# Expert weights as the standing operand, expert channels on partitions, in a vision tower with a mixture of experts

### What is the reference?

```python
def gate(x, gate_w, gate_b):
    scores = jax.nn.softmax(jnp.einsum('td,ed->te', x, gate_w).astype(jnp.float32), axis=-1)
    original_scores = scores
    s = scores + gate_b
    ...
    _, idx = jax.lax.top_k(s, K)                 # K = 2, of the 2 best of 4 groups
    w = jnp.take_along_axis(original_scores, idx, axis=1) * ROUTE_SCALE
    return (w.astype(x.dtype), idx)

def swiglu(h):
    xg = jnp.minimum(h[..., ::2], LIMIT)         # LIMIT = 7, ALPHA = 1.702
    xl = jnp.clip(h[..., 1::2], -LIMIT, LIMIT)
    return xg * jax.nn.sigmoid(ALPHA * xg) * (xl + 1.0)

h1 = jnp.einsum('td,edh->teh', x, W1) + B1       # E = 8, D = 192, H = 2 * 96
h3 = jnp.einsum('td,edh->teh', x, W3) + B3
per_expert = jnp.einsum('tei,eid->ted', swiglu(h1 * h3), W2) + B2
out = jnp.einsum('ted,te->td', per_expert, combine) + shared_ffn(...)
h = _layernorm(h + out)
```

### Which lines change?

Tokens now run through and the weights stand. The nine experts' 96 channels are laid out in seven chunks of 128 partitions (experts 7 and 8 fill the last 32 rows of chunks 0 to 5; chunk 6 has 96), and each chunk has four roles: even and odd channels of h1 and of h3. A block is 384 tokens; there are six. For each block, chunk and role, five passes of 384 columns fill one bank. Each pair of banks (h1 and h3 of one parity) is a unit, and three units of banks rotate. The result stands with channels on partitions, so it feeds the second product without a transpose. Biases are now added by ScalarE and VectorE as scalars of the partition (loaded by 13 small DMAs), where they were two extra rows of the fifth pass; the rest parts of the high channels cover 128 rows rather than 66. A token's share is now a row and not a scalar: the shares are turned by TensorE, copied, written to DRAM and read back by DMA broadcast over the partitions, and GpSimd multiplies them in. Staging copies, transposes of `g` and their copies go away. The loop over blocks is unrolled, and the gate's steps are placed between chunks of blocks 0 and 1.

```diff
@@ -33,9 +33,12 @@
...
+GC = CH = 7
+BLOCK, SUBW = 3, 32
+BLOCKS, BW = TILES // BLOCK, BLOCK * 128
+KROWS = [128] * (CH - 1) + [HID]
+OROWS = [128] * (CH - 1) + [HID + NE]
+TURNS = {(0, 4): ((0, 6),), (1, 4): ((6, 14), (14, 18))}
...
+        w_hi = sb("w_hi", [128, CH, 4, 128], F32R)
+        w_lo = sb("w_lo", [128, CH, 4, 128], F32R)
+        wt_hi = sb("wt_hi", [128, CH, 4, 128], F32R)
+        wt_lo = sb("wt_lo", [128, CH, 4, 128], F32R)
...
+        def of_expert(t, e):
+            if e < CH:
+                return t[:, e, :, 0:HID]
+            c = (e - CH) * GRP
+            return t[:, c:c + GRP, :, HID:128].rearrange("p s r i -> p r s i")
...
+        h3 = sb("h3", [128, 3, BW])
+        prod = sb("prod", [128, 2, BW])
+        xg = sb("xg", [128, 2, BW])
...
+        share_end = sb("share_end", [HID, 2, BW])
+        share = [t.rearrange("p (c n) -> p c n", n=BW) for t in (res_low, res_high)]
...
+            for e in range(NE):
+                row = w13_rest[e // GRP, D1:D1 + 1, e % GRP, :]
+                if e < CH:
+                    sp.dma_start(bias_sb[0:HID, e, :], row.rearrange("o (r i) -> i (o r)", i=HID),
+                                 allow_slow_non_contiguous=True).then_inc(s_bias_in, 16)
...
+            for dst, c, first, n in W2_PARTS:
+                p = first % 128
+                sp.dma_start(w2_sb[dst:dst + n, c, :], w2[p:p + n, first // 128, :]).then_inc(s_w2b, 16)
...
+            def rows_to_dram(first, last):
+                own = slice(first * 128, last * 128)
+                sp.dma_start(comb_dram[:, own], comb_rows[:, own]).then_inc(s_rowd, 16)
+            def shares(b):
+                par, own = b % 2, slice(b * BW, (b + 1) * BW)
+                if b >= 2:
+                    sp.wait_ge(s_g, (b - 1) * CH)
+                sp.dma_start(share[par][0:HID], comb_dram[0:CH - 1, own].unsqueeze(0)
+                             .to_broadcast([HID, CH - 1, BW])).then_inc(s_share[par], 16)
+                sp.dma_start(share_end[:, par, :], comb_dram[CH - 1:CH, own]
+                             .to_broadcast([HID, BW])).then_inc(s_share[par], 16)
+                sp.dma_start(share[par][HID:128, 0:GRP], comb_dram[CH:CH + 1, own].unsqueeze(0)
+                             .to_broadcast([SUBW, GRP, BW])).then_inc(s_share[par], 16)
+            def bias_rows(b):
+                par, own = b % 2, slice(b * BW, (b + 1) * BW)
+                if b >= 2:
+                    sp.wait_ge(s_op, (b - 1) * BLOCK)
+                sp.dma_start(g[HID:HID + NE, par, CH - 1, :], comb_rows[:, own]).then_inc(s_grow[par], 16)
...
+            sp.wait_ge(s_ones, 1)
+            sp.wait_ge(s_rowc, 1)
+            rows_to_dram(0, FIRST)
+            for b in range(2):
+                bias_rows(b)
+            sp.wait_ge(s_rowd, 16)
+            for b in range(2):
+                shares(b)
+            for b in range(1, BLOCKS + 1):
+                for j in range(BLOCK):
+                    if j == BLOCK - 1 and b + 1 < BLOCKS:
+                        if b == 1:
+                            sp.wait_ge(s_rowc, 3)
+                            rows_to_dram(FIRST, TILES)
+                            sp.wait_ge(s_rowd, 32)
+                        shares(b + 1)
+                    store((b - 1) * BLOCK + j)
+                if b + 1 < BLOCKS:
+                    bias_rows(b + 1)
...
+            def free_slot(owner):
+                if owner and owner[0] == "unit":
+                    pe.wait_ge(s_prod, owner[1] + 1)
+                if owner and owner[0] == "turn":
+                    pe.wait_ge(s_rowc, owner[1] + 1)
+            def hidden(b, c, own):
+                slot, owner = SLOTS[b, c, own]
+                free_slot(owner)
+                cols, n = slice(b * BW, (b + 1) * BW), KROWS[c]
+                for role, bank_of in ((own, 2 * slot), (2 + own, 2 * slot + 1)):
+                    for i, (w, x) in enumerate(((w_hi, h_hi), (w_lo, h_hi), (w_hi, h_lo), (wt_hi, h_tail),
+                                            (wt_lo, h_tail))):
+                        mm = nc.tensor.matmul(psum[0:n, bank_of, 0:BW], w[:, c, role, 0:n], x[:, cols],
                                               start=(i == 0), stop=(i == 4))
                 mm.then_inc(s_hid, 1)
...
+            def combine_turned(first, last):
+                slot, owner, n = SLOTS[first]
+                free_slot(owner)
+                pe.wait_ge(s_comb, 1 if first == 0 else 2)
+                for i, t in enumerate(range(first, last)):
+                    mm = nc.tensor.transpose(psum[0:EXPERTS, 2 * slot + i // 4, i % 4 * 128:(i % 4 + 1) * 128],
+                                             comb[:, t, :], id_sb[:, :])
+                mm.then_inc(s_turn, 1)
...
+                    if j == 0 and c in (0, CH - 2, CH - 1):
+                        pe.wait_ge(s_g, b * CH + (c + 1 if c else CH - 2))
+                    if j == 0 and c == CH - 1:
+                        pe.wait_ge(s_grow[b % 2], 16 * (b // 2 + 1))
+                    n = OROWS[c]
+                    mm = nc.tensor.matmul(psum[:, out_bank(t), 0:D], g[0:n, b % 2, c, j * 128:(j + 1) * 128],
+                                          w2_sb[0:n, c, :], start=False, stop=(c == CH - 1), skip_group_check=True)
+                if last == CH:
+                    mm.then_inc(s_op, 1)
+            pe.wait_ge(s_wlo, GRPS * PIECES)
+            for b in range(BLOCKS):
+                for c in range(CH):
+                    for own in range(2):
+                        hidden(b, c, own)
+                    for first, last in TURNS.get((b, c), ()):
+                        combine_turned(first, last)
+                    if b == 1 and c == 1:
+                        pe.wait_ge(s_w2b, 16 * len(W2_PARTS))
+                    if b and c % 2:
+                        residual((b - 1) * BLOCK + c // 2)
+                        experts_out((b - 1) * BLOCK + c // 2, 0, CH)
+            tail = range(TILES - BLOCK, TILES)
+            for t in tail:
+                residual(t)
+                experts_out(t, 0, CH - 1)
+            for t in tail:
+                experts_out(t, CH - 1, CH)
...
+            def own_h3(b, c, own):
+                k, n = (b * CH + c) * 2 + own, KROWS[c]
+                act.wait_ge(s_hid, k + 1)
+                fn(h3[0:n, k % 3, :], psum[0:n, 2 * SLOTS[b, c, own][0] + 1, 0:BW], ACT.Identity, s_h3,
+                   bias=bias_sb[0:n, c, 2 + own:3 + own])
...
+            act.wait_ge(s_bias_in, 16 * (CH + 2 * GRP))
+            for b in range(BLOCKS):
+                for c in range(CH):
+                    for own in range(2):
+                        own_h3(b, c, own)
+                    if b == 0 and c == 0:
+                        act.wait_ge(s_gs, 2)
+                        nc.scalar.activation(prob[:, :, :], score[:, :, :], ACT.Exp).then_inc(s_gx, 1)
+                    own_sigmoid(b, c)
+                    for first, last in TURNS.get((b, c), ()):
+                        rows_copied(first, last)
...
+            def expert_rests(e, low, tail):
+                nc.gpsimd.tensor_tensor(of_expert(w_lo, e), raw_expert(low, e), of_expert(w_hi, e).bitcast(F32),
+                                        ALU.subtract).then_inc(s_wlo, 1)
+                nc.gpsimd.tensor_tensor(of_expert(wt_lo, e), raw_expert(tail, e), of_expert(wt_hi, e).bitcast(F32),
+                                        ALU.subtract).then_inc(s_wlo, 1)
...
+            octet(OCTS - 2, 0, True, {6: (3,), 7: (4,)})
+            octet(OCTS - 1, 1, False, {0: (5,), 4: (6,), 5: (7,), 6: (8,)})
...
+            def shared_out(b, c):
+                k, n, par = b * CH + c, KROWS[c], b % 2
+                pool.wait_ge(s_g1, k + 1)
+                if c == 0:
+                    pool.wait_ge(s_share[par], 48 * (b // 2 + 1))
+                part = share[par][0:n, c, :] if c < CH - 1 else share_end[:, par, :]
+                nc.gpsimd.tensor_tensor(g[0:n, par, c, :], g[0:n, par, c, :], part, ALU.mult).then_inc(s_g, 1)
...
+            pool.wait_ge(s_gl, PAIRS)
+            for par in range(2):
+                nc.gpsimd.memset(share[par][HID:128, GRP:2 * GRP], 1.0).then_inc(s_ones, 1)
+            pool.wait_ge(s_ones, 3)
+            for b in range(BLOCKS):
+                for c in range(CH):
+                    shared_out(b, c)
+                    if b and c % 2:
+                        out_rstd((b - 1) * BLOCK + c // 2)
+            for t in range(TILES - BLOCK, TILES):
+                out_rstd(t)
...
+                V.tensor_tensor(comb[:, ts, :], keep8[:, ts, :], prob[:, ts, :], ALU.mult).then_inc(s_comb, 1)
+            def product(b, c, own):
+                k, n = (b * CH + c) * 2 + own, KROWS[c]
                 dve.wait_ge(s_h3, k + 1)
...
+                V.scalar_tensor_tensor(out=prod[0:n, own, :], in0=psum[0:n, 2 * SLOTS[b, c, own][0], 0:BW],
+                                       scalar=bias_sb[0:n, c, own:own + 1], in1=h3[0:n, k % 3, :],
```

(246 more changed lines are left out.)

150 lines of the change are left out of this document (33 added, 117 removed).

### What does the profiler show before the change?

The page is one execution under the profiler, slowest core; times in us unless marked ns, Lnnn a source line. Parts: engine busy times, 40 slices in busy tenths (PEclk is TensorE's granted clock), DMA queues, the critical chain, the costliest instruction groups (busy, mean ns, idle before and its releaser), DMA issues.

```text
span 587.3 us, 8713 instructions
## 1 busy us (share of the span) xinstructions
PE 496.4 (85%) x2647; PEld 351.4 (60%) x2647; DVE 481.2 (82%) x929; ACT 305.0 (52%) x601; POOL 193.1 (33%) x215
## 2 busy tenths in 40 slices
PE   7678879878798787887585598599999999999995
PEld 6444334334344343433131266599999999999994
DVE  2548999989999999999999863868898877877873
ACT  1557677476774858757762274323333433433441
POOL 0334444544444454444694831011111111111100
PEclk9796998979999998997656576879999999999998
DMA  8227191751907437085463100000000000000000
GB/s 298 70 71 193 35 264 32 173 151 56 256 18 183 138 81 182 13 205 148 104 160 101 47 1 0 2 1 15 7 7 14 7 7 7 13 7 7 13 7 13
DMA packets 17450, 45.58 MB, mean 78 GB/s; under 512 B 2801, under 2 KB 6993, under 8 KB 17431
## 3 DMA queue, kind: packets, MB, share of 16 engines
q1 hardware_dynamic: 16503, 45.03, 28.9%
q10 hardware_dynamic: 928, 0.33, 0.2%
HBM read 41.76 MB, written 3.59 MB: 77 GB/s over the span
## 4 chain that ended last, share of the span: by engine, by line
PE 41%; DMA 13%; ACT 13%; DVE 13%; issue 9%; SPq 6%; POOL 4%; DVEq 0%; ACTq 0%; POOLq 0%
PE psum L558 24%; DMA abar<-lnd_rows 11%; PE psum L586 6%; SPq L273 3%; DVE h L1008 3%; DMA lnd_rows<-lnd 3%; PE psum L569 2%; SPq L280 2%; DVE ch L1020 2%; ACT zr L618 2%; ACT ze L618 2%; ACT abar L618 2%; DVE v L988 2%; ACT L675 2%; POOL vsum L823 1%
## 5 line engine op out<-in xcount | busy, mean ns | idle before, releaser
L823 POOL TENSOR_TENSOR vsum<-v 128x888 f32<-128x888 f32 x63 | 108.1, 1716 | 152.2 <-DVE h L1008 142.3
L1008 DVE TENSOR_TENSOR_SCAN h<-abar,vsum 128x888 f32<-128x888 f32 x64 | 136.0, 2126 | 6.2
L618 ACT ACTIVATE abar<-abar,decay_bias 128x288 f32<-128x288 f32 x186 | 86.0, 526 | 59.8 <-DMA abar<-lnd_rows 59.6
L371 PE MATMUL psum<-u,spread 32*128 32x288 f32 x384 | 53.3, 491 | 41.5 <-POOL u L862 20.7
L618 ACT ACTIVATE h<-psum 128x576 f32<-128x576 f32 x54 | 35.1, 649 | 70.7 <-PE psum L558 70.7
L988 DVE TENSOR_TENSOR v<-psum,b_rows 128x864 f32<-128x864 f32 x64 | 66.3, 1036 | 4.5 <-PE psum L371 4.5
L1020 DVE TENSOR_TENSOR ch<-h,psum 128x864 f32<-128x864 f32 x64 | 66.8, 1043 | 1.5 <-PE psum L388 0.8
L371 PEld LDWEIGHTS psum<-u,spread 32*128 32x128 f32 x384 | 21.3, 198 | 74.7 <-DVE v L988 41.4
L334 PE MATMUL psum<-patch_sb,w_tok_sb 128*128 128x296 f32 x192 | 61.6, 447 | 0.0
L1208 DVE TENSOR_TENSOR prod<-psum,h 128x576 f32<-128x576 f32 x54 | 40.8, 755 | 19.8 <-ACT h L618 19.4
L618 ACT ACTIVATE sg<-xg 128x288 f32<-128x288 f32 x54 | 24.0, 445 | 62.5 <-DVE xg L1212 62.4
(11 more groups left out here) (204 smaller groups left out, 859.4 us busy)
## 6 DMA issues: line engine op xcount, KB each, us to landing
abar<-lnd_rows SPq DMA_DIRECT2D x62, 444.0 KB, 8.4
patch_sb<-in_patches_dram SPq DMA_DIRECT2D x7, 888.0 KB, 11.6
lnd_rows<-lnd SPq DMA_DIRECT2D x48, 37.0 KB
out_dram<-ot SPq DMA_DIRECT2D x18, 96.0 KB, 1.6
raw_low<-in_w_low_dram SPq DMA_DIRECT2D x2, 576.0 KB
raw_tail<-in_w_tail_dram SPq DMA_DIRECT2D x2, 576.0 KB
patch_sb<-in_patches_dram SPq DMA_DIRECT2D x2, 444.0 KB, 5.4
w_tok_sb<-in_w_tok_dram SPq DMA_DIRECT2D x2, 384.0 KB, 4.6
```

The lines of the kernel that those rows point to most:

```text
L371: mm = nc.tensor.matmul(images(bank(i, 128, W))[:, :, 1:], spread[rows, q, :], images(u[rows, par, k * W:(k + 1) * W])[:, :, 1:], start=Tr ...
L618: i = nc.scalar.activation(out, in_, f, **kw)
L823: nc.gpsimd.tensor_tensor(vsum[:, m % 2], v[:, m % 2, 0:3 * W], v[:, m % 2, 1:3 * W + 1], ALU.add).then_inc(s_vs, 1)
L1008: V.tensor_tensor_scan(f3(h[:, :, :]), f3(abar[:, m % AB]), vsum[:, m % 2], 0.0, ALU.mult, ALU.add).then_inc(s_h, 1)
```

### How long did it take before?

| | before |
|---|---|
| time, median of 3 | 583.21 us (580.46 to 588.38) |
| profiled execution: time, span | 589.69 us, 587.3 us |
| PE, PEld, DVE, ACT, POOL busy | 496.4, 351.4, 481.2, 305.0, 193.1 us |
| mean granted TensorE clock | 0.897 |

### What happened to the run time?

New time over old: 0.9891, so faster.

| | before | after |
|---|---|---|
| median of 20 runs | 586.62 us (580.46 to 588.88) | 579.34 us (577.27 to 583.10) |
| ratio | | 0.9891, 95% interval 0.9866 to 0.9916 |
| profiled execution: time, span | 589.69, 587.3 us | 577.92, 576.1 us |
| PE, DVE, ACT, POOL busy | 496.4, 481.2, 305.0, 193.1 us | 484.1, 469.5, 295.8, 219.8 us |

The kernel is 1.1% faster. Single runs of the kernel before differ by 8 us, and its profiled execution took longer than any of the 20, 589.69 us at a mean granted clock of 0.897, so a second trace of it (first experiment, 581.61 us at 0.915) is set beside the first.

A forecast was written before the change was run, and what follows sets the result against it. TensorE's matmuls were to bound the expert stage, VectorE block 0. Block 0 ending near 396 us and five blocks behind it put the last pass near 561 to 563 us, before 572.0; with an equal drain, 574 us, range 560 to 590.

The forecast's parts named there:

- TensorE's matmuls bound the stage: Expert stage from about 388 us: the chain of waits is almost only TensorE's matmuls, a tile taking 11.3 us.
- A block of three tiles falls from 33.9 us to 32.5: Expert stage: transposes go, about 0.75 us a tile; passes gain nothing (24.7 us against 23.9); 8 us less in all.
- The start gains more: Stage start: gate between chunks, replacing TensorE's 6.8 us idle and some 6 us at half speed; block 0 VectorE-bound, 33 to 34 us.
- The drain of 15 us stays about equal: After the last pass: less latency for the last g, but three output tiles in line; 15 us stays about equal.
- The rival: Block 0 at half speed, shares stalling block 1's first output, scan delayed: 15 to 20 us lost, near 592 us; no separate chance.
- block 0 until 396 us and 123 + 39 + 2 behind it: Block 0 ends near 396 us; five blocks follow: 123 us passes, 39 second products and residuals, 2 turned shares.

The follow-up runs named there:

- first experiment: The kernel before, unchanged, run once more for a second trace: 581.61 us, span 579.8 us.

### Why was the prediction right in its direction and size, and wrong about where the time went?

**The outcome and its cause.** The kernel became 1.1% faster (579.34 us against 586.62, ratio 0.9891) because the transposes of the gated result left TensorE, which paces the expert stage. With seven transposes per output tile put back into the changed kernel it took 591.57 us, 12.2 us more, and slower than the kernel before. The change pays for this with 30 more passes, 5.2 us at 0.173, with a second product of 2.36 us a tile where it was 2.28, and with a longer end.

**The forecast time** was 574 us, with a range that held the measured 579.34. Of the 5.3 us between them 3.4 lie in the base: the forecast stood on a median of 583.21 for the kernel before, which over 20 runs was 586.62. The forecast fall was 9 us, the measured one 7.3 by medians and 6.4 by the ratio.

**"TensorE's matmuls bound the stage": held.** In the profile after, TensorE is busy 32.10 of the 32.10 us of a steady block, with a granted clock of 1.00, and VectorE 23.7.

**"A block of three tiles falls from 33.9 us to 32.5": held, the gain somewhat larger.** It took 33.88 and takes 32.10 us, 10.7 us in six blocks where 8 were forecast. The term that was missed is the pass: taken over as 0.177 us, it came out at 0.173. For 840 passes that is 2.9 us. In the kernel before, the passes put in the changed kernel's order, five in a row into one bank, still took 2.65 us for 15. So the order is not the reason; whether the standing or the running operand is was not tried. The Trainium skill (TensorE: Matmul & The Clock Gate, Back-to-back issue gap) gives N / 2.4 + 2.5 ns for the gap of a matmul by itself at the full clock, an estimate of 162.5 ns for 384 columns; neither kernel's trace agrees, with 177 and 173, and the measurement decides.

**"The start gains more": the step that failed.** The prediction counted on the gate's hiding between chunks to save TensorE's gap of 6.8 us and the half speed behind it, and held block 0, the first 384 tokens, to be bound by VectorE: some 34 us for 24.7 us of passes. Up to the end of the first second product the kernel before took 28.5 us in its second trace, whose first passes ran at full speed, for work that takes 19.3 at its steady rate; 9.2 us were lost (12.7 in the first trace, whose first passes ran at half speed). The kernel after, whose first passes ran at full speed too, took 43.3 us for work of 34.4; 8.9 were lost. So against the like trace nothing was gained. That this loss is near the 9 us that the forecast had put on block 0 is luck, for it arose in another way. VectorE's products for block 0 did run until 396 us, as forecast, but they held TensorE up by 1.1 us only, and its passes of block 0 were through by 392. TensorE stood on the way of the shares:

- 2.0 us for the combined shares, beside the 1.1 us for VectorE's products, and 2.7 us for the first shared result, since the shares went through TensorE, ScalarE, DRAM (landed at 396 us) and five GpSimd products of over 1 us each;
- and after the pause of 2.7 us the granted clock was 0.60 between 402.0 and 406.3 us, part of it at 1.2 GHz, so that the next second product took 4.21 us instead of 2.36.

With the shares read from an input that is there from the start, the 2.7 us and the 4.21 us were gone in the trace, and from the first pass to the end it took 210.2 us instead of 213.2; its ratio of 0.9875 (0.9801 to 0.9949) is too wide to confirm it. Without the group ranks and picks of the first six tiles the changed kernel took 575.0 us, 4.3 less; the kernel before without them took 582.6, some 3 less. The gate therefore costs the changed kernel about as much as it cost the old one, or more: the wait was turned into another, and not hidden. In the kernel before, removing 5.1 us of the wait brought only about 3 us, as the passes behind the shorter pause still ran slowly (4.18 us for 15).

**"The drain of 15 us stays about equal": 2 us too low.** From the last pass to the end it took 15.3 and 15.9 us in two traces before and 17.2 after. Three output tiles stand in line, and TensorE waits 2.1 us, where it waited 1.4, for the tile whose bank it needs.

**The rival**, 15 to 20 us lost and 592 us, held three losses together: passes of block 0 at half speed, a stall by the shares' round trip through DRAM, and a scan delayed by the weights' wider rests. The stall was real, 2.7 us and the half speed behind it. Half speed in block 0 itself did not come: the clock stayed at 1.00 through pauses of 0.6 and 2.0 us there. The wider rests cost next to nothing on GpSimd: six subtractions took 1.57 us each for 128 rows, 1.56 for 66, the three others 0.08 us more than before.

**The sum.** The forecast's own terms, block 0 until 396 us and 123 + 39 + 2 behind it, make 560 us for the end of the last pass where it said 561 to 563; measured were 558.9. It also read ten microseconds of work before TensorE's gap, where there were 13.5 (361.6 to 375.1). From the first pass to the end, 222.9 us in the second trace before and 213.2 after: 9.7 less, of which steady blocks make 10.7, the start 0.3, and the end takes 1.3 back. The whole kernel fell by 6.4 to 7.3 us only, so some 2 to 3 us were lost ahead of the stage, and 6.0 between these two executions. In the trace after, the norms ahead of the stage ran at half speed (granted clock 0.50 from 336 to 356 us) and the first pass came at 362.9 us. In the three traces of the changed kernel's variants it came at 360.6, 362.2 and 366.4, in the four of the kernel before and its variants between 356.9 and 361.6. Whether the change itself delays it by a little or single executions differ so stays open.

### What carries over to other kernels?

Where one engine is busy all the time, count its instructions: taking a transpose off it is worth the transposes' time in the chain, and padding that adds passes comes off that gain. A serial step that is spread between other work is hidden only if its result is not needed sooner than before; follow its consumers (here shares through DRAM and a second engine) to the first instruction that waits for them. Compare stretches that start and end with the same work: here the first pass came at 361.6 us in one execution of the kernel before and at 356.9 in the next.

### What did the runs show of the hardware?

- GpSimd's subtraction on 128 x 384 took 1566 ns, on 66 x 384 1561 ns: here the added rows cost nothing. The Trainium skill (GPSIMD Engine Reference, Architecture) agrees: eight cores serve 16 partitions each, so more partitions are more cores at work.
- In the kernel before, 15 passes behind a pause of 6.8 us took 4.14 us in one trace and 4.80 in the other (granted clock 0.61 and 0.50); with the first gate steps left out, behind a pause of 1.8 us, they took 4.18 (0.59), instead of 2.65. In the kernel after, a pause of 2.0 us left the clock at 1.00.
- A pass of 384 columns took 0.177 us with tokens standing and 0.173 with weights standing, in either order of the banks for the first.
- In the kernel after, while GpSimd multiplied chunks without a pause (396.3 to 405.3 us), VectorE's product of two tiles took more than twice as long as a little later. At 402.1 us, with no DMA under way, it took 1.35 us again. So the products moved to GpSimd seem not to be free for VectorE, though no run separates the two engines; TensorE did not wait for it here.

```profile
397.40 1.37 DVE L1321 TENSOR_TENSOR g<-xa,sg 96x384 f32<-96x384 f32 x1
...
409.64 0.55 DVE L1321 TENSOR_TENSOR g<-xa,sg 128x384 f32<-128x384 f32 x1
```
